# GpSimd scatters of the first expert layer: from four semaphores by round to two by parity, with a wait before each

### What does this kernel compute?

```python
def _L0_ffn_ref(x, router_w, expert_bias, gate_proj, up_proj, down_proj):
    TOP_K = 4
    NUM_EXPERTS = 16
    logits = jnp.einsum('bsh,eh->bse', x, router_w) + expert_bias
    scores = jax.nn.softmax(logits, axis=-1)
    top_w, top_idx = jax.lax.top_k(scores, TOP_K)
    top_w = top_w / jnp.sum(top_w, axis=-1, keepdims=True)
    g = jnp.einsum('bsh,khe->bske', x, gate_proj)
    u = jnp.einsum('bsh,khe->bske', x, up_proj)
    act = jax.nn.silu(g) * u
    out = jnp.einsum('bske,keh->bskh', act, down_proj)
    sel = jnp.take_along_axis(out, top_idx[..., None], axis=2)
    return jnp.sum(sel * top_w[..., None], axis=2)
```

### What does the change do?

Before, each scatter raised one of four semaphores, chosen by its pick k, and GpSimd waited on one of them only where it raised `level`. Now scatters raise one of two semaphores in turn, and each scatter from the third on first waits until the last but one before it has landed. Where that one was the last of a pick, `level` is raised there, ahead of the scatter that waited. After the last scatter both semaphores are waited for.

```diff
-        scattered = [sem(f"scattered{k}") for k in range(TOP0)]
+        scattered = [sem(f"scattered{j}") for j in range(2)]
...
+            sent = []
+
             def scatter(t, k):


+                j = len(sent)
+                if j >= 2:
+                    pool.wait_ge(scattered[j % 2], 16 * (j // 2))
+                    if j >= 3 and sent[j - 2] == (NT - 1, sent[j - 2][1]):
+                        reached_level(sent[j - 2][1])
+                sent.append((t, k))
                 n = t * TOP0 + k
                 pool.indirect_dma_start(
                     out=xg, out_offset=bass.IndirectOffsetOnAxis(ap=slots[:, n:n + 1], axis=0),
-                    in_=XB[:, t, :], in_offset=None).then_inc(scattered[k], 16)
-
-            def landed(k):
-
-
-                pool.wait_ge(scattered[k], 16 * NT)
+                    in_=XB[:, t, :], in_offset=None).then_inc(scattered[j % 2], 16)
+
+            def reached_level(k):
+
+
                 if k > 0:
                     pool.wait_ge(level, k)
                 pool.tensor_tensor(round_mark[:, 0:1], round_mark[:, 1:2], round_mark[:, 2:3], ALU.add).then_inc(level, 1)
...
             for k in range(TOP0 - 1):
                 for t in range(HALF, NT):
                     scatter(t, k)
-                    if k > 0 and t == HALF + 1:
-                        landed(k - 1)
             for t in range(NT):
                 scatter(t, TOP0 - 1)
-                if t == 1:
-                    landed(TOP0 - 2)
-            landed(TOP0 - 1)
+            for j in range(2):
+                pool.wait_ge(scattered[j], 16 * len(sent) // 2)
+            reached_level(TOP0 - 1)
             pool.wait_ge(level, TOP0)
```

### What did one profiled run look like?

One profiled execution on the slowest core, in us unless ns is written; L12 is line 12 of the kernel. 1 busy time (PEld: TensorE's weight loads), 2 busy tenths in 40 slices (PEclk: granted clock), 3 DMA queues, 4 the chain that ended last, 5 costly groups with the idle time before them and its releaser, 6 DMA issues.

```text
span 612.6 us, 9612 instructions
## 1 busy us (share of the span) xinstructions
PE 538.7 (88%) x3085; PEld 440.6 (72%) x3085; DVE 324.3 (53%) x718; ACT 223.3 (36%) x526; POOL 348.9 (57%) x316
## 2 busy tenths in 40 slices
PE   8999986179989979597989769799999999999995
PEld 4666676069888879476646339788888888888884
DVE  4636686725674434123698967471453343333375
ACT  3645542325556655313511011343222222222233
POOL 3484023777998855660178753035658576589080
PEclk9979997679999998888989877899999999999998
DMA  8999892255776765430000043002532343334012
GB/s 251 373 387 386 289 348 71 103 159 182 224 233 204 215 196 151 134 87 17 1 1 1 0 120 113 1 1 61 156 103 78 104 127 105 79 111 127 30 68 70
DMA packets 72865, 83.71 MB, mean 137 GB/s; under 512 B 7617, under 2 KB 63698, under 8 KB 72818
## 3 DMA queue, kind: packets, MB, share of 16 engines
q1 hardware_dynamic: 33490, 38.90, 21.2%
q10 hardware_dynamic: 35968, 35.26, 17.3%
q0 software_dynamic: 3360, 8.93, 4.7%
HBM read 48.61 MB, written 34.47 MB: 136 GB/s over the span
## 4 chain that ended last, share of the span: by engine, by line
PE 63%; DMA 9%; DVE 9%; issue 4%; POOL 4%; ACT 2%; ACTq 0%; POOLq 0%; DVEq 0%
PE PS L1846 47%; DMA FA<-yg,tix 5%; DMA FA<-xg 4%; POOL xg L691 3%; DVE FA L1804 2%; DVE PS L1786 2%; PE PS L2299 2%; PE PS L2188 1%; PE PS L1921 1%; PE PS L1943 1%; PE PS L2083 1%; PE PS L2212 1%; PE PS L2113 1%; PE PS L2311 1%; PE PS L2105 1%
## 5 line engine op out<-in xcount | busy, mean ns | idle before, releaser
L1846 PE MATMUL PS<-XH,EW 128*128 128x512 f32 x400 | 133.6, 399 | 0.0
L1846 PEld LDWEIGHTS PS<-XH,EW 128*128 128x128 f32 x400 | 76.2, 191 | 16.4 <-DVE EW L1207 0.5
L1576 DVE TENSOR_TENSOR FA<-OGATE,PS 128x512 f32<-128x512 f32 x42 | 28.9, 688 | 106.8 <-ACT OGATE L1015 91.9
L1846 PE MATMUL PS<-EW,XH 128*128 (+2 forms) x252 | 77.1, 389 | 3.4 <-issue 2.0
L1846 PE MATMUL PS<-XL,EW 128*128 128x512 f32 x200 | 79.3, 396 | 0.0
L1015 ACT ACTIVATE OGATE<-PS 128x512 f32<-128x512 f32 x48 | 28.7, 597 | 127.8 <-PE PS L1846 127.8
L1846 PE MATMUL PS<-EW 128*128 128x256 f32 x288 | 62.8, 283 | 0.5 <-DVE W1L L1581 0.4
L808 POOL TENSOR_TENSOR FA<-FA,QT 128x1024 f32<-128x1024 f32 (+1 forms) x16 | 37.4, 2339 | 39.2 <-DVE FA L1804 39.2
L1846 PE MATMUL PS<-EW,W1L 128*128 128x256 f32 x192 | 54.3, 283 | 0.0
L1846 PEld LDWEIGHTS PS<-EW 128*128 128x128 f32 x288 | 49.3, 190 | 4.0 <-DVE W1L L1581 1.2
L1846 PEld LDWEIGHTS PS<-EW,XH 128*128 128x128 f32 x252 | 44.6, 197 | 8.0 <-issue 2.7
(11 more groups left out here) (385 smaller groups left out, 1217.7 us busy)
## 6 DMA issues: line engine op xcount, KB each, us to landing
xg<-EQ ACTq DMA_DIRECT2D x1, 16384.0 KB, 60.9
EG<-in_gateup SPq DMA_DIRECT2D x16, 448.0 KB, 4.1
yg<-EQ ACTq DMA_DIRECT2D x1, 6016.0 KB, 20.2
FA<-xg ACTq DMA_DIRECT2D x47, 128.0 KB, 2.4
yg<-FA ACTq DMA_DIRECT2D x47, 128.0 KB, 2.4
ED<-in_down SPq DMA_DIRECT2D x16, 224.0 KB, 4.5
EG<-in_gateup SPq DMA_DIRECT2D x16, 192.0 KB, 3.4
FA<-in_gateup SPq DMA_DIRECT2D x16, 192.0 KB, 2.9
```

Of the source, the lines that this page charges most:

```text
L1576: dve.tensor_tensor(mixed[:, i % MIXED, :], sil_t[:, i % 2, :], bank(step_bank(i) + 1), ALU.mult).then_inc(mixed_dve, 1)
L1846: ins = pe.matmul(o, l, r, start=start and i == 0, stop=stop and i == n - 1, skip_group_check=True)
```

### How fast was the old version?

| | before |
|---|---|
| median of 3 runs (range) | 615.64 us (615.52 to 615.67) |
| the profiled execution | 614.44 us |
| its span | 612.6 us |
| PE busy | 538.7 us (88%) |
| POOL (GpSimd) busy | 348.9 us (57%) |
| DMA_INDIRECT xg<-XB,tix, line 691 | 32, 31.2 us busy, mean 975 ns |
| idle of GpSimd just before them | 19.4 us |
| share of line 691 in the chain that ended last | 3% |

### Did it help?

New time over old: 1.0098, so slower.

The change makes the kernel slower. Over 20 executions of each on the same chips the changed kernel took 620.38 us in the median and the kernel before 614.91 us; the ratio is 1.0098 with a 95% interval of 1.0068 to 1.0127, about 6.0 us.

The account below looks back on a forecast made before the run. The chain was taken to run through GpSimd's scatters to level 1, then the first tile load to TensorE. Delays of 1.2 and 0.7 us less 0.9 gave 1.0 us later: 616.6 us, range 615.5 to 618.4 us.

Parts of the forecast that it names:

- That depth two binds: GpSimd's scatters: landing 2.4 us after issue plus 0.26 us makes later pairs take 2.66 us instead of 2.55.
- Level 1, the signal that lets the first tile load go: First tile load: 1.2 us plus 0.7 less 0.9 makes it 1.0 us later.
- the wait for the first landing: Third scatter: begins 3.86 us after the first instead of about 2.69, so 1.2 us later.
- The 13 scatter steps from there to the 16th: Scatters up to the 16th: six pairs at 2.66 us instead of 2.55 add 0.7 us.
- Raising the level ahead of the next scatter: Level 1 raised before the 18th scatter, no longer after it: about 0.9 us earlier.
- That this delay goes into the time in full: TensorE's work behind the first tile load shifts with that load, 1.0 us later.
- The end of the scatters: GpSimd: 1.2 us and 15 pairs of 0.11 give about 2.9 us later, level 4 near 146.8 us.
- the way to more: Landings of 2.7 us and above beside tile loads: level 4 holds the loads, time near 618 us.
- I estimate that TensorE doesn't wait for them: GpSimd's weight splits begin 2.9 us later, but TensorE doesn't wait, as it never waited for GpSimd there.
- The way to faster: Scatters land quicker with two in flight, waits never hold, levels come 0.9 us earlier: 614.8 us; faster by over 0.2%: 0.08.

### Why was the prediction wrong?

The main cause: with two scatters outstanding each waits for the landing of the last but one, the scatter phase on GpSimd grows from 42.9 to 49.7 us, and GpSimd is late for all it does afterwards. With three outstanding, and the levels raised where the kernel before raised them, the cost is gone (1.0012 of before, interval 0.998 to 1.0043). With the scatters untouched and GpSimd busy for 7.5 us ahead of the weight splits most or all of it is there (1.011, interval 1.0067 to 1.0153; the change itself 1.0098).

- **That depth two binds** was forecast, and rightly: a landing takes 2.4 us or more, the next scatter starts 0.26 us or so after it, and two free ones take 2.55 us. In the changed kernel's quiet stretch the pairs took 2.66 to 2.68 us, as forecast, but for one. The Trainium skill, page "DMA: Bandwidth & Descriptors", section "Anatomy of one DMA — SWDGE (gpsimd) path", has about 2.0 us fixed plus the bytes at 436 GB/s for a DMA of GpSimd, most of it until the write is confirmed; by this page the 128 KB of a scatter would take an estimated 2.3 us. The trace agrees, with a median of 2.4 us.
- **Level 1, the signal that lets the first tile load go, was forecast 1.0 us later and came 2.1 us later.** Mis-sized was above all the wait for the first landing: 4.3 us in the changed kernel's trace, 3.6 us in that of before, so that the third scatter came 1.9 us later and not 1.2 us. The 13 scatter steps from there to the 16th added 1.2 us and not 0.7; one scatter of 1.45 us in place of 0.97 makes up this difference. Raising the level ahead of the next scatter gave 1.0 us back, forecast 0.9.
- **That this delay goes into the time in full** fits the runs. Levels 1 to 3 raised some 2.5 us late, and nothing else changed, cost 1.0043 of before (2.6 us; interval 1.0004 to 1.0082, so 0.2 to 5.0 us).
- **The end of the scatters, forecast 2.9 us later, came 6.8 us later.** The sum took the quiet landing of 2.4 us for all pairs. Once tile loads and stores ran beside the scatters the median landing was 2.7 us, with waits of up to 1.26 us before a scatter; the last 14 steps alone grew from 18.1 to 21.9 us. The prediction had named this as the way to more, at near 618 us, and then left it out of its sum. The same page of the Trainium skill, section "Latency and other measured facts", states an HBM access latency of 0.2 us on average and 2 us at high load; the trace agrees in direction, with 2.4 us in the quiet stretch and 2.7 us in the loaded one, though it doesn't tell the memory's part from that of the shared DMA engines.
- **The step that failed most is "I estimate that TensorE doesn't wait for them"**, by which GpSimd's later weight splits were counted as free and its work behind them was not counted at all. Of waits by name it is nearly true: TensorE has none for GpSimd in the changed kernel's trace, and with GpSimd busy for 7.5 us ahead of the splits one of 0.43 us. But after the scatters GpSimd goes through 13 weight splits of over 5 us each and then 32 gathers with two outstanding, and TensorE's next stage waits for the gathers: 8.2 us in all in the trace before. So TensorE does wait for GpSimd, one stage further on. In the trace before, GpSimd's own waits during the splits come to 3.8 us in all, 1.6 us the longest, so they can't absorb 6.8 us; in the changed kernel the first gather came 9.0 us and the last 7.3 us later after the first scatter than before. Additions of 6.7 us put just ahead of the gathers, with all splits on time, cost 1.0091 of before (interval 1.0050 to 1.0132, so 3.1 to 8.1 us), and TensorE waited 14.3 us for the gathers; with GpSimd busy ahead of the splits it was 15.3 us. In the changed kernel it was 7.1 us, as TensorE's own tiles ended late as well: from the first scatter to its wait for the gathers it took 159.6 us there, 151.8 before.
- **TensorE's own part.** TensorE's first tile began 2.1 us later after the first scatter, which is part of these 7.8 us. Another part has a cause that the prediction didn't name. In the changed kernel it stood idle for 3.16 us at one tile. That ended 0.26 us after VectorE had finished the low part of the tokens, and VectorE was late there because two steps that took 0.17 and 0.69 us before took 2.21 and 2.44 us beside GpSimd's splits. The change moved the splits against VectorE's work. What this costs was not measured by itself: with GpSimd busy ahead of the splits TensorE's idle time without a named releaser was 2.0 us, as before, and the kernel was slow all the same.
- **The way to faster**, quicker landings with two in flight, did not come: the median landing was 2.4 us in both traces.

By these sizes the two effects don't add up, though the intervals are too wide to show it. Late levels alone cost 2.6 us, GpSimd's lateness alone 5.6 to 6.8 us, and the change, which has both, 6.0 us. Both end in the same gathers, so I take it that the later of the two counts; no run shows this by itself. With paced scatters in the first part only (level 1 late by 2.7 us, the first split by 3.7 us) it was 4.2 us, in the second part only (level 1 on time, the split late by 4.4 us) 4.6 us. How the 6.0 us divide between late tile loads, splits, gathers and a lower granted clock stays open: the intervals are about 2.5 us wide to either side, as much as most differences between these runs. In the two kernels with only GpSimd kept busy the last gather moved by 3.1 and 2.7 us, and an estimated 1.9 and 1.0 us of their cost go with a mean granted clock lower by 0.008 and 0.004 (2.4 us per 0.01, from executions of the kernel before that took 614.1 us at 0.937 and 611.9 us at 0.946 in the mean).

### What carries over to other kernels?

How many DMAs may be outstanding is to be judged by the landing time over the issue interval, with the landing of a loaded stretch and of the first one taken, not the quiet median: here 2.4 to 4.3 us against 1.27 us, so two bind and three hardly do. An engine that runs through several stages one after the other can be late for its last stage even if nobody is seen waiting for it next: follow it to that stage before its lateness is called free, and measure there what is left of it. With 6.7 us of work put ahead of the gathers the first of them started 8.6 us late and the last 2.7 us. Moving the signal ahead of the next scatter won 1.0 us, but the waits that carried it took more.

### What was unexpected of the hardware?

The first scatter lands much later than the rest: after 3.6 us in the trace before and in all four others in which the first scatters go out freely, against a median of 2.4 us. Where a later scatter waited for it, it was later still: 4.3 us in the changed kernel's trace, and by the scatter that waited some 4.5 us with only the first 18 paced and 3.9 us with three outstanding. Why is not shown. With waits at depth three even that held GpSimd for only about 0.2 us: the fourth scatter came 1.51 us after the third, all others 1.27 to 1.40 us after the one before.

The same instruction of VectorE on 128x16 elements took 0.17 us in one trace and 2.21 us in another, where GpSimd's splits ran beside nearly all of it.

And the same instructions ahead of the scatters took 5.4 us longer in one profiled execution than in another, where the granted clock of one 20 us stretch fell from 1.00 to 0.68; the runs of the kernel before spread from 608 to 623 us, more than the whole effect.
